# Four layers of graph network on one core: one-hots made for four blocks of edges at a time, the third weight product on GpSimd

**Profile.** How to read it: one execution, slowest core, us unless ns; L and a number is a source line. 1 busy time by engine, 2 the same in 40 slices (tenths; PEclk the granted TensorE clock), 3 DMA queues, 4 the chain that set the end, 5 groups by cost and what they waited for, 6 DMA issues and landing times.

```text
span 11324.1 us, 160372 instructions
## 1 busy us (share of the span) xinstructions
PE 8671.2 (77%) x51313; PEld 4313.1 (38%) x51313; DVE 5127.9 (45%) x17441; ACT 1831.8 (16%) x2970; POOL 3523.7 (31%) x3526
## 2 busy tenths in 40 slices
PE   6777777777688999799999999998888544444453
PEld 5222222223354555433333333333333244444443
DVE  4999999999755444300000000000000254555555
ACT  0012333455200000011111111000000011111111
POOL 1111111000000000144545445452000277777774
PEclk6999999999889999899999999999999755555555
DMA  1022323344578999899999999999999633333334
GB/s 25 18 86 120 135 106 126 133 163 167 167 269 309 365 364 356 296 389 385 392 386 388 391 386 390 386 389 405 410 410 409 225 60 57 59 58 59 59 61 42
DMA packets 1500021, 2660.86 MB, mean 235 GB/s; under 512 B 567637, under 2 KB 949749, under 8 KB 1478583
## 3 DMA queue, kind: packets, MB, share of 16 engines
q1 hardware_dynamic: 1380535, 2467.16, 59.4%
q0 software_dynamic: 111680, 114.40, 5.2%
q10 hardware_dynamic: 7536, 76.01, 1.7%
HBM read 2330.11 MB, written 359.04 MB: 237 GB/s over the span
## 4 chain that ended last, share of the span: by engine, by line
SPq 35%; DVE 30%; PE 18%; issue 6%; POOL 6%; DMA 3%; DVEq 1%; ACT 1%; POOLq 0%; ACTq 0%
SPq L624 27%; DVE slots L1387 15%; PE ps L1156 13%; SPq L613 7%; POOL slots L760 6%; DVE slots L1384 5%; DVE slots L1385 4%; DMA slots<-hv_d,JS 2%; PE ps L1242 2%; PE ps L1032 1%; DVEq L1773 1%; DVE adapt L1763 1%; PE ps L1166 1%; DVE slots L1760 1%; DVE slots L1765 1%
## 5 line engine op out<-in xcount | busy, mean ns | idle before, releaser
L1156 PE MATMUL ps<-slots,F 128*49 128x448 f32 x13720 | 3194.0, 560 | 324.3 <-DMA slots<-W_d 323.4
L814 POOL DMA_INDIRECT coef_d<-work,IS x1568 | 1517.9, 968 | 3721.8 <-DVE work L1626 3270.0
L760 POOL DMA_INDIRECT slots<-hv_d,JS x1664 | 1717.4, 1032 | 1754.8 <-DVE JS L1748 1254.1
L1156 PEld LDWEIGHTS ps<-slots,F 128*49 128x49 f32 x13720 | 1008.7, 127 | 2238.3 <-issue 2211.0
L1387 DVE TENSOR_SCALAR slots<-side,slots 128x128 bf16<-128x128 bf16 x7374 | 1854.4, 308 | 0.0
L1067 PE MATMUL ps<-slots 128*128 128x392 bf16 x7374 | 1653.0, 333 | 0.0
L1242 PE MATMUL ps<-slots 128*128 128x49 f32 x3328 | 758.0, 415 | 922.0 <-DVE slots L1767 922.0
L1156 PE MATMUL ps<-slots 128*49 128x448 bf16 x14406 | 1389.8, 354 | 62.6 <-DVEq L1740 41.5
L1065 PE MATMUL ps<-slots 128*128 128x392 bf16 x2458 | 836.4, 340 | 617.3 <-DVE slots L1387 574.1
L1635 DVE COPY ST<-ps 49x448 f32<-49x448 f32 x238 | 149.4, 628 | 2428.8 <-PE ps L1156 2421.6
L1242 PEld LDWEIGHTS ps<-slots 128*128 128x128 f32 x3328 | 725.4, 330 | 965.5 <-issue 965.5
(11 more groups left out here) (275 smaller groups left out, 6015.6 us busy)
## 6 DMA issues: line engine op xcount, KB each, us to landing
slots<-W_d SPq DMA_DIRECT2D x980, 1568.0 KB, 18.8
slots<-Cb_d SPq DMA_DIRECT2D x686, 784.0 KB, 6.6
W_d<-slots SPq DMA_DIRECT2D x56, 2744.0 KB, 8.0
Cb_d<-slots SPq DMA_DIRECT2D x56, 1372.0 KB, 12.0
coef_d<-TMP ACTq DMA_DIRECT2D x8, 5355.0 KB, 16.3
slots<-coef_d SPq DMA_DIRECT2D x208, 204.0 KB
work<-ea_d SPq DMA_DIRECT2D x196, 160.0 KB, 15.0
ea_d<-in_edge_attr ACTq DMA_DIRECT2D x25, 1250.0 KB, 6.0
```

The lines of the kernel that those rows point to most:

```text
L760: return g.indirect_dma_start(out=to, out_offset=None, in_=table, in_offset=bass.IndirectOffsetOnAxis(ap=index, axis=0))
L814: g.indirect_dma_start(out=coef_d[:, :], out_offset=bass.IndirectOffsetOnAxis(ap=IS[q][:, c:c + 1], axis=0), in_=CO[:, q, c, :], in_offset ...
L1156: ins = nc.tensor.matmul(part[h][o:o + D1, 0:HALF].rearrange("p (u n) -> p u n", u=UPH), FP[parity][:, m % 3, t, 0:D1] if bf16 else Fb[par ...
```

**Timings so far.**

- time, median of 3: 11329.3 us (11327.03 to 11335.89)
- profiled execution: time: 11325.85 us
- profiled execution: span: 11324.1 us
- VectorE busy, whole span: 5127.9 us (45%)
- TensorE busy, whole span: 8671.2 us (77%)
- from 1200 to 1800 us: VectorE / TensorE / ScalarE / GpSimd busy: 598.27 / 462.34 / 218.35 / 61.53 us of 600
- the same stretch: granted TensorE clock, share of full speed: 0.99
- chain of waits, 0 to 3100 us, VectorE lines L1387, L1384, L1385: 53.1%, 18.3%, 13.1%
- chain of waits: this part begins, next part begins: 257.42 us, 2943.23 us

**Computes.**

```python
edge_index = jnp.stack([src, dst])          # 200000 edges, sorted by dst
x = _layernorm(x + _L0_gnn_ref(x, edge_index, ...))             # agg = segment_sum(x[src], dst), twice
x = _layernorm(x + _L1_gnn_ref(x, edge_index))                  # 5 steps of the same sum
x = _layernorm(x + _L2_gnn_ref(x, edge_weight, src, dst))       # 10 steps, messages times edge_weight
x = _layernorm(x + _L3_gnn_ref(x, edge_index, edge_attr_40, edge_weight, ...))

def step(f, _):                                                 # of layer 2
    msg = f[src] * edge_weight[:, None]
    agg = jax.ops.segment_sum(msg, dst, num_segments=n)
    return (1.0 - ALPHA) * agg + ALPHA * feat_0, None
```

**Modification.** VectorE makes its one-hots with `tensor_tensor` for four jobs at once, in two buffers of four jobs (four buffers of one job before). The compared and the multiplied values, one for each edge and partition, become a second operand that is repeated along the row. The lane one-hot is compared once, and the weighted ones are products of it with a weight part: two on VectorE, the third on GpSimd, which now has this work between its fetches. The edge values are kept in bf16 (the weight in f32 until it is split), and `OH_D` moves to space in `Fb[1]`. TensorE waits once in four jobs, for VectorE and for GpSimd. Two smaller uses of the space (`look_over`, the flags) move with it.

```diff
-NB = 4
+NB = 2
+TOGETHER = 4
+GROUPED = -(-N_JOBS // TOGETHER)
...
-        OH_S = [carve(4 * P // 2, BF16, slots).rearrange("p (k n) -> p k n", k=4) for _ in range(NB)]
-        OH_D = [carve(WCOLS // 2, BF16, slots) for _ in range(NB)]
+        OH_S = [carve(4 * TOGETHER * P // 2, BF16, slots).rearrange("p (k j n) -> p k j n", k=4, j=TOGETHER) for _ in range(NB)]
-        cols = [carve(5 * P, of=slots).rearrange("p (k n) -> p k n", k=5) for _ in range(2)]
+        cols = [carve(5 * P // 2, BF16, slots).rearrange("p (k n) -> p k n", k=5) for _ in range(2)]
+        weight = [carve(P, of=slots) for _ in range(2)]
+        dest_words = TOGETHER * WCOLS // 2
+        OH_D = [Fb[1][:, :, :].rearrange("p t d -> p (t d)")[:, u * dest_words:(u + 1) * dest_words].bitcast(BF16)
+                .rearrange("p (j n) -> p j n", j=TOGETHER) for u in range(NB)]
...
@@ GpSimd @@
-            for b in range(BATCHES):
+            def third_part(n):
+                j = n * TOGETHER
+                k = min(TOGETHER, N_JOBS - j)
+                u, c, b = n % NB, slice(j % P, j % P + k), j // P % 2
+                g.wait_ge(s_lane_hot, n + 1)
+                g.tensor_tensor(OH_S[u][:, 3, 0:k, :], OH_S[u][:, 0, 0:k, :], cols[b][:, 4, c].unsqueeze(2).to_broadcast([P, k, P]), ALU.mult).then_inc(s_third, 1)
+
+            def fetch(b):
                 if b >= 2:
                     g.wait_ge(s_tp, b - 1)
                 for k in range(8):
                     gather(fetched[b % 2].rearrange("p e k -> p (e k)")[:, k * 2 * FINE:(k + 1) * 2 * FINE], rec_d[:, :], rows_i[:, b, k:k + 1]).then_inc(s_fetch[b % 2], 16)
-                if b == 1:
-                    g.wait_ge(s_nodes, 64)
-                    g.wait_ge(s_e2d, 16)
-                if b >= 1:
-                    for t in node_tiles[3 * (b - 1):3 * b]:
+
+            fetch(0)
+            fetch(1)
+            g.wait_ge(s_nodes, 64)
+            g.wait_ge(s_e2d, 16)
+            per = P // TOGETHER
+            for b in range(BATCHES):
+                if b + 2 < BATCHES:
+                    third_part(b * per)
+                    fetch(b + 2)
+                for n in range(b * per + (1 if b + 2 < BATCHES else 0), min((b + 1) * per, GROUPED)):
+                    third_part(n)
+                    k = n - b * per
+                    if k in (8, 16, 24) and 3 * b + k // 8 - 1 < TILES:
+                        t = 3 * b + k // 8 - 1
                         gather(stab[:, t, :], emb[:, :], zi[:, t:t + 1]).then_inc(s_gat, 16)
                         gather(dtab[:, t, 0:G], e2_d[:, :], zi[:, t:t + 1]).then_inc(s_gat, 16)
...
@@ TensorE @@
-                u = j % NB
+                u, at = j // TOGETHER % NB, j % TOGETHER
...
-                pe.wait_ge(s_onehot, j + 1)
+                if at == 0:
+                    pe.wait_ge(s_onehot, j // TOGETHER + 1)
+                    pe.wait_ge(s_third, j // TOGETHER + 1)
...
-                nc.tensor.matmul(oC, OH_S[u][:, 0, :], OH_D[u], **edge)
+                nc.tensor.matmul(oC, OH_S[u][:, 0, at, :], OH_D[u][:, at, :], **edge)
                 for m in range(3):
-                    ins = nc.tensor.matmul(oW, OH_S[u][:, 1 + m, :], OH_D[u], start=k == 0 and m == 0, stop=k == CAP[w] - 1 and m == 2)
+                    ins = nc.tensor.matmul(oW, OH_S[u][:, 1 + m, at, :], OH_D[u][:, at, :], start=k == 0 and m == 0, stop=k == CAP[w] - 1 and m == 2)
...
@@ VectorE @@
-            def one_hots(j):
-                u, c, b = j % NB, slice(j % P, j % P + 1), j // P % 2
-                if j >= NB:
-                    v.wait_ge(s_jobs, j - NB + 1)
-                v.tensor_scalar(OH_D[u], iota_w, cols[b][:, 0, c], None, ALU.is_equal)
-                v.tensor_scalar(OH_S[u][:, 0, :], iota_b, cols[b][:, 1, c], None, ALU.is_equal)
-                for m in range(3):
-                    ins = v.tensor_scalar(OH_S[u][:, 1 + m, :], iota_b, cols[b][:, 1, c], cols[b][:, 2 + m, c], ALU.is_equal, ALU.mult)
+            def one_hots(g):
+                j = g * TOGETHER
+                n = min(TOGETHER, N_JOBS - j)
+                u, c, b = g % NB, slice(j % P, j % P + n), j // P % 2
+                if g >= NB:
+                    v.wait_ge(s_jobs, (g - NB + 1) * TOGETHER)
+                per_edge = lambda k, width: cols[b][:, k, c].unsqueeze(2).to_broadcast([P, n, width])
+                lanes_hot = OH_S[u][:, 0, 0:n, :]
+                v.tensor_tensor(lanes_hot, iota_b.unsqueeze(1).to_broadcast([P, n, P]), per_edge(1, P), ALU.is_equal).then_inc(s_lane_hot, 1)
+                v.tensor_tensor(OH_D[u][:, 0:n, :], iota_w.unsqueeze(1).to_broadcast([P, n, WCOLS]), per_edge(0, WCOLS), ALU.is_equal)
+                v.wait_ge(s_lane_hot, g + 1)
+                for m in range(2):
+                    ins = v.tensor_tensor(OH_S[u][:, 1 + m, 0:n, :], lanes_hot, per_edge(2 + m, P), ALU.mult)
                 ins.then_inc(s_onehot, 1)
...
-                one_hots(j)
+                if j % TOGETHER == 0:
+                    one_hots(j // TOGETHER)
```

More of the change, by code:

```diff
@@ L292, in gnn_kernel @@
         stageC = [carve(TILES * UNIT // 2, BF16, slots).rearrange("p (t n) -> p t n", n=UNIT) for _ in range(2)]
-        OH_S = [carve(4 * P // 2, BF16, slots).rearrange("p (k n) -> p k n", k=4) for _ in range(NB)]
-        OH_D = [carve(WCOLS // 2, BF16, slots) for _ in range(NB)]
+        OH_S = [carve(4 * TOGETHER * P // 2, BF16, slots).rearrange("p (k j n) -> p k j n", k=4, j=TOGETHER) for _ in range(NB)]
         fetched = [carve(2 * P, I32, slots).rearrange("p (e k) -> p e k", k=2) for _ in range(2)]
-        cols = [carve(5 * P, of=slots).rearrange("p (k n) -> p k n", k=5) for _ in range(2)]
+        cols = [carve(5 * P // 2, BF16, slots).rearrange("p (k n) -> p k n", k=5) for _ in range(2)]
+        weight = [carve(P, of=slots) for _ in range(2)]
+        flags = carve(D, of=slots)
         ints = [carve(P, I32, slots) for _ in range(4)]
         keyed = [carve(2 * P, of=slots).rearrange("p (k n) -> p k n", k=2) for _ in range(2)]
-        wpart = carve(P // 2, BF16, slots)
         wrest = carve(P, of=slots)
@@ L394, in gnn_kernel @@
         s_onehot = sem("s_onehot")
+        s_lane_hot = sem("s_lane_hot")
+        s_third = sem("s_third")
         s_jobs = sem("s_jobs")
@@ L892, in take_columns @@
                 if b >= 2:
-                    act.wait_ge(s_onehot, P * (b - 1))
-                act.copy(cols[b % 2][:, 0:3, :], bank[6 + b % 2][:, 0:3 * P].rearrange("p (k n) -> p k n", k=3)).then_inc(s_cols, 1)
+                    act.wait_ge(s_onehot, P // TOGETHER * (b - 1))
+                    act.wait_ge(s_third, P // TOGETHER * (b - 1))
+                act.copy(cols[b % 2][:, 0:2, :], bank[6 + b % 2][:, 0:2 * P].rearrange("p (k n) -> p k n", k=2))
+                act.copy(weight[b % 2], bank[6 + b % 2][:, 2 * P:3 * P]).then_inc(s_cols, 1)
             def look_over(g):
@@ L900, in look_over @@
                 if g:
-                    act.wait_ge(s_over, g)
+                    act.wait_ge(s_over, 2 * g)
                 for k, t in enumerate((slice(0, TILES // 2), slice(TILES // 2, TILES))):
-                    to = (B, Fb[1])[k][:, :, :].rearrange("p t d -> p (t d)").bitcast(BF16)[:, 0:(t.stop - t.start) * UNIT].rearrange("p (t n) -> p t n", n=UNIT)
-                    ins = act.activation(to, stageC[g % 2][:, t, :], ACT.Relu, bias=limit[:, :], accum_out=over[:, 2 * g + k:2 * g + k + 1])
-                ins.then_inc(s_over, 1)
+                    if k:
+                        act.wait_ge(s_over, 2 * g + 1)
+                    to = B[:, :, :].rearrange("p t d -> p (t d)").bitcast(BF16)[:, 0:(t.stop - t.start) * UNIT].rearrange("p (t n) -> p t n", n=UNIT)
+                    act.activation(to, stageC[g % 2][:, t, :], ACT.Relu, bias=limit[:, :], accum_out=over[:, 2 * g + k:2 * g + k + 1]).then_inc(s_over, 1)
             def evict(w):
@@ L912, in evict @@
                     act.wait_ge(s_store[g % 2], 32 * (g // 2))
-                    act.wait_ge(s_over, g - 1)
+                    act.wait_ge(s_over, 2 * g - 2)
                 if wi == 2 and g >= 1:
@@ L1072, in _ @@
             pe.wait_ge(s_large, 1)
-            nc.tensor.transpose(bank[3][0:D, 0:P], cols[0][:, 0, 0:D], ident[:, :]).then_inc(s_largeT, 1)
+            nc.tensor.transpose(bank[3][0:D, 0:P], flags, ident[:, :]).then_inc(s_largeT, 1)
             def lookups():
@@ L1369, in weight_parts @@
                 v.wait_ge(s_cols, b + 1)
[L1370 to L1376, removed]
-            def one_hots(j):
-                u, c, b = j % NB, slice(j % P, j % P + 1), j // P % 2
-                if j >= NB:
-                    v.wait_ge(s_jobs, j - NB + 1)
-                v.tensor_scalar(OH_D[u], iota_w, cols[b][:, 0, c], None, ALU.is_equal)
-                v.tensor_scalar(OH_S[u][:, 0, :], iota_b, cols[b][:, 1, c], None, ALU.is_equal)
-                for m in range(3):
```

(13 more changed lines are left out.)

**Outcome.** The kernel now needs 2.1% more time.

| | before | after |
|---|---|---|
| time, median of 4 | 11328.17 us (11326.62 to 11335.89) | 11566.64 us (11564.41 to 11581.74) |
| span of the profiled execution | 11324.1 us | 11564.6 us |
| the part that builds the matrices, by the chain of waits and VectorE's timeline | 257 to 2943 us | 257 to 3185 us |

The ratio after / before is 1.021, 95% interval 1.0194 to 1.0226: slower by 238 us. The part alone is 242 us longer, so the loss lies there. In it VectorE was busy 2676.5 us before and 2722.5 us after, and without work 9.5 us before and 205.5 us after. One-hots for four jobs at once thus did not make VectorE's own time shorter, and it also stands still for some 200 us.

The account below looks back on a forecast made before the run. VectorE was taken to bound the part that builds the matrices. 11329 us before, plus 285 us for turns with GpSimd's product and 110 us for fetches, gave about 11,720 us, range 11,000 to 12,000.

Parts of the forecast that it names:

- VectorE's own work: Matrix-building part: four VectorE instructions for four jobs, priced like f32 ones, take 3.5 us, not 4.24; alone saves 455 us.
- the two engines take turns at SBUF: Each group of four jobs: VectorE and GpSimd's product alternate, likelier than side by side; group lasts 4.7 us.
- The size of that term: GpSimd's product adds 1.2 us to VectorE's 3.5 us in each of 615 groups; net loss 285 us.
- The stalls at the fetches: GpSimd's eight fetches in one piece, some 11 us, outlast two buffers: about 6 us in 18 batches, 110 us.
- the other side: Engines do not hold each other up: 455 us saved, 110 us of fetches lost, about 10,985 us; chance of faster 0.29.

**Why the prediction was right, and where its terms were off.**

**The cause of the loss.** The kernel became 238 us slower because the GpSimd product costs more than the grouping gives, in two ways. In the part that builds the matrices VectorE works through 615 groups of four jobs. Its own four instructions in a group, measured with the third product left out, keep it busy for 2220.0 us in the part, 456.5 us less than the 2676.5 us before. Beside the GpSimd product the same instructions are busy for 2722.5 us: 502.5 us more. And VectorE stands still for 205.5 us in place of 9.5 us: 196 us more. -456.5 + 502.5 + 196 = +242 us, the growth of the part from 2686 to 2928 us. Without the third product the kernel took 10,920 us; with all three products on VectorE 11,248 us, about 70 us less than the kernel before took beside it.

**VectorE's own work, predicted at 3.5 us for four jobs and a saving of 455 us: right.** With the third product left out, a group lasted 3.51 us and VectorE's busy time fell by 456.5 us. Pricing the bf16 instructions like f32 ones of equal length was right: 512 elements took 0.68 us where the f32 instructions of the kernel before gave 0.69 us, 1568 took 1.78 us against 1.79 us. The Trainium skill, VectorE: DVE Perf Modes, section "What auto-detection actually checks", has `tensor_tensor` reach its doubled rate only if every tensor is 16-bit with step 1 or -1; the operand that repeats one value here has step 0, and the trace agrees with its 0.68 us.

**That the two engines take turns at SBUF: the hold-up was right, and is now shown.** It was an assumption, taken as the likelier case. With VectorE idle GpSimd's product takes 1.02 us, beside it 2.52 us: by the timeline it waits for VectorE's 1568-element instruction to end, and then VectorE's product waits for it. Two VectorE products take 2.12 us in place of 1.29 us, the first 1.52 us and the second 0.68 us. Writing alone does not do it: when GpSimd filled the same tile with zeros and read nothing, the fill took 0.52 us in the middle of VectorE's 1568-element instruction, and VectorE's group lasted 3.51 us, not 4.35 us. A fill differs from the product in its operation too, so that it is the reading fits these runs but is not isolated by them. The Trainium skill, SBUF — State Buffer, section "Who interferes with whom", says that a VectorE instruction with two SBUF inputs contends with a GpSimd instruction that reads SBUF, not with one that only writes it; the 2.52 us of the product and the 0.52 us of the fill agree.

**The size of that term: too high.** The forecast added 1.2 us for GpSimd's product to a group and got 4.7 us, 285 us of net loss over 615 groups. Measured are 0.84 us and 4.35 us: 0.1 us more than before in a group, some 60 us over the part. The product alone is 1.02 us, within the 0.67 to 1.33 us estimated; the sum took a value near the upper bound. It also added the whole length, and VectorE lost only 0.84 of the 1.02 us; where the other 0.18 us go, no run shows.

**The stalls at the fetches: the mechanism right, the size too low.** GpSimd makes its eight fetches for a batch in one piece and owes TensorE the third product meanwhile; forecast were 6 us of standstill in each of 18 batches, 110 us. With the fetches spread over the groups VectorE's wait for TensorE fell from 195.5 to 7.7 us, so it is about 188 us, some 10 us a time. The term left out is TensorE's clock: in the stretch read closely, TensorE had a granted clock of 0.50, the 1.2 GHz level, before and after the 8.20 us in which it waited for GpSimd, and took 5.3 us for the group that VectorE was waiting for, where a group at full clock took 2.81 us. That is 2.5 us. Another 1.5 us is in GpSimd's queue: the eight fetches and their gaps took 12.5 us instead of 11. The forecast's 6.3 us (11 us less one group of 4.7 us), 2.5 us and 1.5 us make about the 10 us measured, by this one stretch; no run changed the clock alone.

**The sum.** 285 + 110 = 395 us were forecast, 238 us measured: 11,567 us against 11,720 us, right in direction and inside the range of 11,000 to 12,000 us, but with one term some 225 us too high and the other nearly 80 us too low. That they partly cancelled is luck, and the range was wide enough to hold a gain of 300 us as well. The case forecast as the other side (no hold-up, 10,985 us) did not occur; with the third product gone altogether the kernel did reach 10,920 us, so its sum was sound and only its condition false.

**What to carry to other kernels.**

Before moving an elementwise product from a busy VectorE to GpSimd, look at the operands: here VectorE's instructions read two tensors in SBUF and GpSimd's piece read SBUF too, the two alternated, and the 0.60 us saved on VectorE cost it 0.84 us. If the receiving engine also has long work in its queue, that work is best spread (more buffers for the consumer would be another way, which no run tried): eight fetches in one piece cost 188 us in 18 places, and spreading them brought the kernel from 11,567 to 11,404 us. And a stall of TensorE can cost more than its length: here the group behind it ran at the lower clock and took 5.3 us instead of 2.8 us.

**What the runs showed of the hardware that was not expected.**

An indirect DMA of GpSimd took up to 65.85 us while VectorE ran its two-input instructions back to back. Before the change the gathers took 1.09 us in the mean. With the product gone from GpSimd, the first gather of the node table in a batch took 65.8 us in 13 batches of the kernel with three products on VectorE, and 56.2 us in 13 batches of the kernel without the third product (about the length of 16 groups in either kernel). One of them, with three products on VectorE:
```profile
1517.54 65.85 POOL L767 DMA_INDIRECT work<-in_L_gnn_emb,side  x1 [50.54 <-DVE slots L1417]
1583.69 0.94 POOL L767 DMA_INDIRECT work<-e_d,side  x1 [0.30 <-issue]
```
It ended at 1583.39, while VectorE was at the short instructions with one input or few elements that split the weights of the next batch (1582.36 to 1583.7), and with zeros written by GpSimd it ended after 10.01 us, at 1576.10, 0.8 us after VectorE had stopped at 1575.28. The gathers right behind it took 0.94 to 2.05 us though VectorE was at its groups again, so a plain turn-taking does not explain it; the cause stays open. In the two kernels without GpSimd's product these gathers also stood behind a wait of GpSimd for VectorE's lane one-hot, but in the kernel with zeros they came 0.16 us after the fill, so a gather right behind another instruction of GpSimd can be long too. It cost nothing where nobody waited for GpSimd, and about 240 us where TensorE did. The Trainium skill, SBUF — State Buffer, section "Who interferes with whom", tells of a probe in which `tensor_tensor` did not stall a DMA issued by GpSimd; here a stream of them went with a gather of 65.85 us, so for this kernel the measurement decides.
